# First key weights loaded in two halves, GpSimd's transfers held back, one exponential moved, in a gated cross-attention block

## What was changed

The first chunk's key weights come in two halves of 512 columns, the left one first of all transfers of the SyncE queue, then the first context chunk, then the right half; a new semaphore reports the left half. On ScalarE the exponential of the expert's choice moves from before the first chunk's two weight parts to behind them, and the logarithm of the third round keeps its place between context and weights. GpSimd first makes its two constants (`half_neg`, `ident`), then waits until VectorE has written the left low part of the second chunk, and only then issues its seven transfers (gates, null keys, null values, mask, output gain).

```diff
+        s_first_in = sem("s_first_in")
@@ sync
-            for c in range(CC):
+            sp.dma_start(stage[:, 0, LEFT], chunks[0][:, LEFT]).then_inc(s_first_in, 16)
+            sp.dma_start(ctx_in[:, 0, :], ctx_t[0:P, :]).then_inc(s_ctx_in[0], 16)
+            sp.dma_start(stage[:, 0, RIGHT], chunks[0][:, RIGHT]).then_inc(s_stage_in[0], 16)
+            for c in range(1, CC):
                 sp.dma_start(ctx_in[:, c, :], ctx_t[c * P:(c + 1) * P, :]).then_inc(s_ctx_in[c], 16)
                 load_stage(c, chunks[c])
@@ scalar
             for c in range(CC):
                 act.wait_ge(s_ctx_in[c], 16)
                 act.activation(ctx_hi[:, c, :], ctx_in[:, c, :], ACT.Copy).then_inc(s_ctx_hi, 1)
+                if c == 2:
+                    act.wait_ge(s_ra, 3)
+                    act.activation(route[:, 9, 1:2], route[:, 9, 0:1], ACT.Ln).then_inc(s_ra, 1)
+                if c == 0:
+                    act.wait_ge(s_first_in, 16)
+                else:
+                    act.wait_ge(s_stage_in[c % 3], 16)
+                act.activation(wk_hi[:, c, LEFT], stage[:, c % 3, LEFT], ACT.Copy).then_inc(s_wk_hi, 1)
+                if c == 0:
+                    act.wait_ge(s_stage_in[0], 16)
+                act.activation(wk_hi[:, c, RIGHT], stage[:, c % 3, RIGHT], ACT.Copy).then_inc(s_w_hi, 1)
                 if c == 0:
                     act.wait_ge(s_rd, 1)
                     act.activation(route[:, 4, :], route[:, 0, :], ACT.Exp, bias=route[:, 8, 0:1],
                                    accum_out=route[:, 9, 0:1]).then_inc(s_ra, 1)
-                if c == 2:
-                    act.wait_ge(s_ra, 3)
-                    act.activation(route[:, 9, 1:2], route[:, 9, 0:1], ACT.Ln).then_inc(s_ra, 1)
-                act.wait_ge(s_stage_in[c % 3], 16)
-                act.activation(wk_hi[:, c, LEFT], stage[:, c % 3, LEFT], ACT.Copy).then_inc(s_wk_hi, 1)
-                act.activation(wk_hi[:, c, RIGHT], stage[:, c % 3, RIGHT], ACT.Copy).then_inc(s_w_hi, 1)
@@ gpsimd
+            pool.memset(half_neg[:], -0.5)
+            pool.memset(ident[:], 0.0).then_inc(s_ident, 1)
+            pool.wait_ge(s_ident, 1)
+            pool.affine_select(out=ident[:], in_=ident[:], compare_op=ALU.not_equal, fill=1.0, base=0,
+                               pattern=[[-1, P]], channel_multiplier=1).then_inc(s_ident, 1)
+            pool.wait_ge(s_wk_lo, 2)
             pool.dma_start(gates[:, 0:1], g_xattn.partition_broadcast(P)).then_inc(s_const_in, 16)
...
             pool.dma_start(gout[:], g_out.partition_broadcast(P)).then_inc(s_gout_in, 16)
-            pool.memset(half_neg[:], -0.5)
-            pool.memset(ident[:], 0.0).then_inc(s_ident, 1)
-            pool.wait_ge(s_ident, 1)
-            pool.affine_select(out=ident[:], in_=ident[:], compare_op=ALU.not_equal, fill=1.0, base=0,
-                               pattern=[[-1, P]], channel_multiplier=1).then_inc(s_ident, 1)
```

## The computation

```python
def flamingo(x, ctx, mask, g_xattn, g_ffn, g_norm, null_kv, Wq, Wkv, Wout, g_out, W, b, logits, u):
    q = (layer_norm(layernorm(x)) * g_norm) @ Wq            # 8 x 512 x 1024
    k, v = split(ctx @ Wkv)                                 # 8 x 77 x 1024 each
    k, v = concat(null_kv[0], k), concat(null_kv[1], v)     # 78 rows a head
    attn = softmax(where(mask, (q * s) @ (k * s).T, -max))  # s = 64 ** -0.25
    x = x + tanh(g_xattn) * layer_norm((attn @ v) @ Wout) * g_out
    idx = argmax(log_softmax(logits) - log(-log(u)))
    return x + tanh(g_ffn) * (layernorm(x) @ W[idx] + b[idx])
```

## The kernel as it stood

| what | value |
|---|---|
| median of 3 runs | 752.82 us (750.21 to 754.03) |
| the profiled execution's own time | 750.78 us |
| span of the profile | 749.0 us |
| TensorE matmul busy | 735.3 us (98%) |
| weight load busy | 580.7 us (78%) |
| VectorE busy | 542.9 us (72%) |
| ScalarE busy | 303.5 us (41%) |
| GpSimd busy | 269.2 us (36%) |
| granted clock, mean | 1.0 |

### One profiled run, no edit

How to read it: one execution, slowest core, us unless ns; L and a number is a source line. 1 busy time by engine, 2 the same in 40 slices (tenths; PEclk the granted TensorE clock), 3 DMA queues, 4 the chain that set the end, 5 groups by cost and what they waited for, 6 DMA issues and landing times.

```text
span 749.0 us, 11690 instructions
## 1 busy us (share of the span) xinstructions
PE 735.3 (98%) x3958; PEld 580.7 (78%) x3958; DVE 542.9 (72%) x1022; ACT 303.5 (41%) x523; POOL 269.2 (36%) x247
## 2 busy tenths in 40 slices
PE   7999999999999999999999999999999999999996
PEld 7987777877877778777777787777777787778765
DVE  5957867986579766886579765887479855588465
ACT  7534453542344442543235442544335433444331
POOL 2113434343233432344233442344233532243313
PEclk9999999999999999999999999999999999999999
DMA  7954330201112002200122002110021002000201
GB/s 223 334 187 123 97 125 0 68 16 38 68 32 64 22 14 84 67 14 22 42 73 64 8 28 84 45 37 22 28 70 25 0 36 85 9 0 16 71 9 76
DMA packets 29247, 45.50 MB, mean 61 GB/s; under 512 B 10641, under 2 KB 10657, under 8 KB 29225
## 3 DMA queue, kind: packets, MB, share of 16 engines
q1 hardware_dynamic: 28933, 44.87, 18.1%
q0 software_dynamic: 288, 0.35, 0.2%
q10 hardware_dynamic: 4, 0.00, 0.0%
HBM read 31.77 MB, written 13.43 MB: 60 GB/s over the span
## 4 chain that ended last, share of the span: by engine, by line
PE 89%; DVE 6%; DMA 2%; ACT 1%; POOL 1%; issue 1%; SPq 0%; DVEq 0%; ACTq 0%
PE ps L482 24%; PE ps L484 23%; PE ps L483 23%; PE ps L568 9%; PE ps L602 7%; PE ps L491 2%; PE ps L546 2%; DMA stage<-in_L_xattn_Wkv 1%; DMA stage<-in_L_xattn_Wq 1%; POOL prob L1203 1%; DVE row L974 1%; DVE wv_lo L837 0%; DVE row L967 0%; DVE y_stat L1111 0%; DVE x_stat L851 0%
## 5 line engine op out<-in xcount | busy, mean ns | idle before, releaser
L1203 POOL TENSOR_TENSOR prob<-prob,s_top 128x624 f32<-128x624 f32 x63 | 93.3, 1481 | 295.1 <-DVE s_top L1101 295.1
L1212 POOL TENSOR_TENSOR prob<-prob,s_rcp 128x624 f32<-128x624 f32 x63 | 82.8, 1314 | 126.6 <-DVE s_rcp L1049 126.6
L778 ACT ACTIVATE q_hi<-ps 128x512 fp32r<-128x512 f32 x64 | 38.1, 596 | 164.2 <-PE ps L484 164.2
L482 PE MATMUL ps<-wo_hi,o_hi 128*128 128x512 f32 x252 | 104.3, 414 | 0.0
L482 PE MATMUL ps<-xt_hi,wq_hi 128*128 (+1 forms) x256 | 103.0, 403 | 0.1
L484 PE MATMUL ps<-xt_lo,wq_hi 128*128 (+1 forms) x256 | 100.4, 392 | 0.0
L483 PE MATMUL ps<-xt_hi,wq_lo 128*128 (+1 forms) x256 | 99.9, 390 | 0.0
L484 PE MATMUL ps<-wo_lo,o_hi 128*128 128x512 f32 x252 | 99.5, 395 | 0.0
L483 PE MATMUL ps<-wo_hi,o_lo 128*128 128x512 f32 x252 | 99.5, 395 | 0.0
L1012 DVE TENSOR_TENSOR prob<-ps,mask_bias 128x312 f32<-128x312 f32 x128 | 61.1, 477 | 38.0 <-PE ps L484 37.6
L1088 DVE TENSOR_TENSOR o_lo<-ps,o_hi 128x512 fp32r<-128x512 f32 x63 | 43.5, 690 | 42.4 <-ACT o_hi L808 42.4
(11 more groups left out here) (130 smaller groups left out, 1505.2 us busy)
## 6 DMA issues: line engine op xcount, KB each, us to landing
xin<-in_x SPq DMA_DIRECT2D x32, 256.0 KB, 3.0
x_res<-in_x SPq DMA_DIRECT2D x8, 1024.0 KB, 5.4
out<-row SPq DMA_DIRECT2D x30, 256.0 KB, 2.0
stage<-in_L_xattn_Wkv SPq DMA_DIRECT2D x6, 512.0 KB, 6.4
k_dram<-k_st SPq DMA_DIRECT2D x8, 308.0 KB, 4.9
k_raw<-k_dram SPq DMA_DIRECT2D x16, 154.0 KB, 2.7
v_sb<-v_dram SPq DMA_DIRECT2D x16, 154.0 KB
stage<-in_L_xattn_Wq SPq DMA_DIRECT2D x4, 512.0 KB, 5.4
```

The costliest lines, as they stand in the source:

```text
L482: pe.matmul(out_ap, a_hi, b_hi, start=(first and n == 0), stop=False)
L778: act.activation(q_hi[:], ps[:, WORK, :], ACT.Copy).then_inc(s_q_hi, 1)
L1203: pool.tensor_tensor(prob[:, i, :, :], prob[:, i, :, :], spread(s_top[:]), ALU.subtract)\
L1212: pool.tensor_tensor(prob[:, i, :, :], prob[:, i, :, :], spread(s_rcp[:]), ALU.mult)\
```

## Expected

Loads, splits and first key matmuls bound the first 20 us, TensorE the rest. A gain of about 1.5 us, mostly eaten by VectorE's 1.6 us mask wait, was summed to 0.4 us faster: 752.4 us, range 750.0 to 755.0.

## Timing with the edit

The edit hardly moved the run time (+0.28%).

The changed kernel took 753.85 us (median of 18 runs, 752.23 to 755.14) against 751.98 us for the kernel before (18 runs, 749.92 to 754.03): a ratio of 1.0028, with a 95% interval of 1.0018 to 1.0038. It is slower by about 2 us, where 0.4 us faster was forecast. The profiled execution took 754.49 us, its span is 752.6 us, and its mean granted clock 0.995. One run of 2271.74 us, of the kernel without the output gain's transfer and with the late mask, is left out of its ratio.

The account below looks back on a forecast made before the run.

Parts of the forecast that it names:

- The change acts in the first 20 us, and the loop behind passes on what comes: Start phase: only the first 20 us change; TensorE, 674.2 of 680 us filled, bounds the loop and loses no work.
- TensorE's first work moves up by 0.7 us: First chunk: TensorE's real work, at 7.84 us before, starts about 0.7 us sooner, with the left half ahead of the context.
- The exponential costs a few tenths: ScalarE: the exponential, in slack before, now sits between the first and second chunk and costs a few tenths of a us.
- The third chunk comes up to 0.8 us sooner: Third chunk, limited by its load: GpSimd's transfers out of the way may bring it forward by up to 0.8 us.
- The mask lands near 18.8 us: GpSimd's mask transfer: issued near 13.6 us, with 5.2 us to land as a gate took, it comes at 18.8 us.
- So VectorE waits 1.6 us, and a gain of 1.5 us pays for it: VectorE, using the mask at 17.16 us before, waits 1.6 us, which eats most of a gain of about 1.5 us.
- The other side, 757 us, by a mask that takes 8.5 us to land: Mask lands at 22.1 us, VectorE stands still 4.9 us, kernel takes about 757 us; chance of slower 0.07.

## Afterwards

### Why the prediction was wrong

**The main cause.** The mask comes too late for VectorE. GpSimd holds its seven transfers until VectorE has split part of the second chunk and then issues them one behind the other, so the mask, the sixth, is issued at 14.11 us and lands at 18.94 us. VectorE reaches the mask at 15.64 us and stands for 3.3 us; the evictions behind it in the same stream come late; TensorE finds no free bank and idles for 2.0 us; then, in the profiled execution, it runs at half clock for 3 us. The first query matmul starts 2.46 us late there, and the median time goes from 751.98 to 753.85 us. Two kernels that differ in nothing but where the mask is issued show that its place has a price, each measured in a series of its own against the kernel before: with no transfer of the output gain in either, the one with the mask ahead of the wait took 0.9997 of the time before (0.9988 to 1.0006), the one with the mask behind it 1.0039 (1.0022 to 1.0057), about 3 us more.

**The second wait behind it.** With the mask alone moved ahead of GpSimd's wait the kernel still took 1.0016 of the time before, against 1.0028 for the whole change: the 256 KB of the output gain, last of the seven, now move while the first tokens load, whose tiles took 7.6 to 8.0 us to land, not 4.9 to 5.5, and VectorE waited 1.4 us for them. Without that transfer as well, they took 5.6 to 6.2 us and the loss was gone (0.9997). The two waits do not add up: behind the mask's 3.3 us nobody waited for the tokens, taking away the mask's wait alone brought back less than half of the loss, and taking away the output gain's transfer alone brought back none (1.0039). And with both gone nothing was won: the gates, held back with the rest, kept ScalarE waiting for 1.5 us, and VectorE behind it for 1.2 us, so the first split of the value weights began at 17.81 us, hardly sooner than the 18.07 us of before. The Trainium skill, "DMA: Bandwidth & Descriptors", section "Issuing engines are not separate DMA queues", says that transfers of the sync, scalar and GpSimd engines run on the same 16 DMA engines and interleave; by these landing times the traces agree.

**Step by step.** The forecast was 752.4 us, 0.4 us faster. Its range of 750.0 to 755.0 us holds the measured 753.85 us, but that range is wide enough for a small change to either side, and the direction was wrong.

- *The change acts in the first 20 us, and the loop behind passes on what comes:* it passed the delay on, right. The delay itself ran on to 42 us.
- *TensorE's first work moves up by 0.7 us:* wrong, 0.05 us (7.84 to 7.79 us). The left half was there in time, but the context, now second, landed so late that its high part began at 5.49 us, not 3.73 us; what the weights won the context lost.
- *The exponential costs a few tenths:* right as far as it goes. With the new loads and the moved exponential alone, the runs with a mean granted clock of 0.999 or more were 0.5 us slower (751.07 against 750.60 us). What the exponential does together with GpSimd's wait was not seen; see the other two parts.
- *The third chunk comes up to 0.8 us sooner:* right; TensorE's 0.84 us wait before it was gone. It is GpSimd's part that does this: with the other two parts alone TensorE still waited three times for key weights, 2.0 us in all.
- *The mask lands near 18.8 us:* right, 18.94 us, in part by luck: it was issued at 14.11 us and not 13.6, and landed in 4.83 us and not the 5.2 us taken from a gate.
- *So VectorE waits 1.6 us, and a gain of 1.5 us pays for it:* this is the step that failed. As it stands it does not even give the 0.4 us faster, since 1.5 less 1.6 is a loss of 0.1 us. And the wait was mis-sized. It was counted from 17.16 us, when the kernel before used the mask, and then a gain on the same stream was set against it. But a transfer that lands at a fixed time is a floor: VectorE came 1.5 us sooner (15.64 us) and waited 3.3 us instead. The two are a maximum and no sum. Without the gain of 1.5 us the terms of the prediction itself gave a loss of 1.6 us; the first split of the value weights was in fact 1.81 us late (19.88 against 18.07 us).
- *Nothing was said of the clock:* the 2 us of idle TensorE were followed by a stretch at half clock that cost an estimated 1.3 us of work, and VectorE's last token part was ready at 41.27 us while TensorE worked on values until 42.20 us. I put the 0.9 us between the two down to the clock; no run took the fall away alone. But the loss does not hang on it: the three runs of the changed kernel with a mean granted clock of 1.0 took 752.23 to 752.59 us, while 18 runs of the kernel before with 0.999 or more, in another series, took 750.36 to 751.59 us, a difference of medians of 1.9 us. The Trainium skill, "TensorE: Matmul & The Clock Gate", Part 1, says that the array's clock is halved when the engine has been idle; the trace agrees, with 0.50 granted after 1.99 us without a matmul, though that is a shorter stretch than the section names, and here the measurement decides.
- *The other side, 757 us, by a mask that takes 8.5 us to land:* the right mechanism with a wrong size. The DMA engines were 49% busy while the mask was under way, from 14.11 to 18.94 us, against 87% from 4.08 to 12.58 us in the kernel before, and it landed in 4.8 us, not 8.5.

**The other two parts.** The halves of the first key weights and the moved exponential, alone, gave a ratio of 1.0004 (0.9995 to 1.0014): no gain, and by the runs at full clock a loss of 0.5 us. In the whole change they seem to do more. The exponential, with a table load of 1.28 us, now stands ahead of the second context part on ScalarE, and the chain of waits runs from there to the split that lets GpSimd go. That split began at 10.39 us, and at 9.05 us with GpSimd's part alone, where the mask landed at 17.59 us. The first split of the value weights was 0.47 us late with GpSimd's part alone, 0.35 us with the other two alone, and 1.81 us with all three. This is read from one trace of each; no run put the exponential back alone.

**What stays open.** With the mask and the output gain both ahead of GpSimd's wait one series gave 1.0028 and another 1.0006, with first query matmuls at 39.78 and 40.80 us; between these two traces of one kernel the last load of query weights differed by 1.1 us (4.46 and 5.54 us to land). So the start of the queries in a single trace is no measure finer than 1 us, and the sizes of the shares are known to some tenths of a per cent only.

### What to carry to other kernels

A transfer that is moved out of a busy stretch is paid for where its data is first used: read that use from the trace, find what stands behind it in the same in-order stream, and put the issue early enough for the landing, with the issues ahead of it on its queue counted. When a change speeds up a stream and also sets a fixed landing time in it, take the later of the two and do not subtract the one from the other. When taking away a wait brings little, follow the chain again: the next one may stand right behind it.

### What the runs showed of the hardware

A stretch of 2 us without a matmul, on a TensorE that was full before and behind it, was followed by a granted clock of 0.50 over some 3 us, and one of 2.5 us likewise; the 0.84 us without work at 15 us in the kernel before were not. Shorter stretches near the end can do it too, and not each time: behind waits of 1.42 and 0.86 us the clock fell to 0.50 in the profiled execution of the changed kernel and stayed at 1.00 in that of the kernel before. The clock makes one kernel's time come in steps: of 33 runs of the kernel before, the 18 with a mean granted clock of 0.999 or more took 750.36 to 751.59 us, the 14 at 0.997 or 0.998 took 751.73 to 752.78 us. Of the changed kernel's 18 runs only 3 had the full clock (752.23 to 752.59 us); 10 ran at 0.997 or 0.998, and 5 at 0.995 took up to 755.14 us.

Small transfers are not quick: 0.5 KB of gates took 4.0 us from issue to landing and 77 KB of mask 4.8 us in the same stretch, so the size alone does not give the time. GpSimd's issues took 0.5 to 0.7 us each, so five ahead of a transfer put it off by 2.8 us.
